# An attention stage rebuilt as a three-batch pipeline, ahead of a mixture of experts

## The chip, the cores and the metric

The kernel runs on one core of a Trainium2 chip. A core has five engines that run their own instruction streams and wait for each other on semaphores: TensorE (PE in the rows; PEld is its weight load), VectorE (DVE), ScalarE (ACT), GpSimd (POOL) and SyncE (SP, which here only starts DMAs). TensorE multiplies into PSUM, from which VectorE and ScalarE read. The metric is the device time of one execution in microseconds (us); the median of three runs of the kernel before is 616.43 us.

## The reference, cut to what matters

Sixteen batches of 128 tokens with 256 features pass through a gated cross attention with 8 heads of 32 features, and then through a layer of 8 experts of which each token takes its best 2.

```
x = x + tanh(g_xattn) * attention(layernorm(x), ctx, ctx, mask)
    # q, k, v = products with Wq, Wk, Wv plus biases; w = q.k / sqrt(32)
    # w = where(mask == 0, -1e10, w); softmax over keys; times v; product with Wo plus bias
h = layernorm(x)
bids = sigmoid(h @ conf_w.T + conf_b) * wealth
# the 2 best experts of each token, weighted by the softmax of their 2 bids
x = x + tanh(g_ffn) * sum over the 2 experts of weight * (silu(h @ gate) * (h @ up)) @ down
```

## The kernel before

The program has two stages. The attention stage (`phase_a`) takes the sixteen batches one by one. It normalises a batch, projects queries, keys and values, computes scores and probabilities, adds the attended values to x, normalises again, picks each token's two experts and scatters every token's row into the regions of its two experts in a buffer in HBM. The expert stage (`phase_b`) then walks over the experts' blocks of 128 rows, 39 in this execution. It starts once the attention stage has ended on every engine.

Nothing in the attention stage is scheduled by the program: each engine has a function `step(k)` whose lines are its order for good, and a wait in one of them holds all that stands behind it on that engine. One step works on several batches at once: in step k TensorE computes scores of batch k (L512), turns the probabilities of batch k-1 (L526) and multiplies them with the values (L539), and makes the output product of batch k-2 (L502) and the expert confidences of batch k-2 (L556). Routing of batch k-3 follows. Steps 0 to 5 and 12 to 18 are written out, those between are a loop.

The lines that the prediction speaks of: VectorE reads scores out of PSUM and applies the mask (L687) that it has prepared from the integers (L670), then takes the largest score of each row (L700). ScalarE takes the eight exponentials (L449). GpSimd divides the probabilities by their sums (L357), and the divided ones are turned (L526). A first GpSimd operation of each normalisation is the reciprocal root (L332). ScalarE makes the normalised rows, two copies each for the second normalisation (L427). `split_piece` (L324) is GpSimd's share in preparing the first expert's weights: two pieces at the start and two in steps 16 and 18. `L639` clears a weight buffer once, near the start. GpSimd starts the scattering DMAs (L379), two for a batch.

## Time and profile before

| What | Value |
|---|---|
| runs | 615.16, 616.43, 616.95 us |
| profiled execution, first to last instruction | 615.2 us |
| attention stage, until GpSimd's first work for the experts | 221.58 us |
| expert stage, the rest | 393.62 us |
| mean granted TensorE clock in the two stages (1.00 is 2.4 GHz) | 0.83 and 0.98 |
| TensorE, VectorE, ScalarE, GpSimd busy in the attention stage | 154.7, 159.0, 117.2, 116.7 us |

The profile gives no duration of its own for the profiled execution beyond its span of 615.2 us; the runs lie from 0 to 1.8 us above that. In the rows below a number of the form 128x256 is partitions by elements. A 32-bit product stands as two instructions, so `x8` are four products. The clock column gives the share of full speed that was granted: 0.50 is 1.2 GHz and 1.00 is 2.4 GHz.

### The profile page before, as it was taken

What the parts mean: (1) busy time and instruction counts of PE and PEld (TensorE: products, weight loads), DVE (VectorE), ACT (ScalarE), POOL (GpSimd) and SP (SyncE); (2) the same over time, 40 slices, a digit from 0 to 9 for tenths busy, and PEclk for the clock granted to TensorE, in tenths of its full rate; (3) what the DMA queues carried; (4) which work ended last, traced back from release to release, by engine and by line L of the source; (5) the groups of instructions that cost most, each with busy time, mean ns of one, the idle gap of its engine ahead of it and who ended that gap; (6) DMA issues with size and microseconds to landing.
All of it is one profiled execution on the core that took longest, in us unless ns stands there. A gap on an engine that the chain in (4) does not pass through costs nothing.

```text
span 615.2 us, 12658 instructions
## 1 busy us (share of the span) xinstructions
PE 524.8 (85%) x3139; PEld 428.8 (70%) x3140; DVE 334.1 (54%) x904; ACT 273.0 (44%) x684; POOL 250.8 (41%) x320
## 2 busy tenths in 40 slices
PE   3787887878777129898999999999899999999992
PEld 3566666666565127786888888888778888888881
DVE  5687878778875627849333433334943333333331
ACT  1775555657555128757233332334843233232320
POOL 3655554555644515838312212123771212212212
PEclk9997968879975559999999999999999999999997
DMA  8431211121200049767211111116411111111111
GB/s 298 176 136 57 74 53 56 56 65 51 67 27 35 34 147 315 268 207 269 34 26 26 26 29 31 26 26 187 155 27 32 28 26 26 27 33 26 26 26 17
DMA packets 26584, 49.93 MB, mean 81 GB/s; under 512 B 3392, under 2 KB 22848, under 8 KB 24512
## 3 DMA queue, kind: packets, MB, share of 16 engines
q1 hardware_dynamic: 17968, 32.57, 15.6%
q0 software_dynamic: 7296, 9.47, 8.9%
q10 hardware_dynamic: 1296, 7.61, 4.0%
q8 instruction: 9, 0.15, 0.1%
q14 instruction: 15, 0.12, 0.1%
HBM read 36.89 MB, written 12.75 MB: 81 GB/s over the span
## 4 chain that ended last, share of the span: by engine, by line
PE 57%; issue 2%; DVE 1%; DMA 1%; ACT 1%; POOL 0%; DVEq 0%; SPq 0%; POOLq 0%; ACTq 0%
PE ps_g L884 18%; PE ps_u L884 17%; PE ps_y L900 10%; PE ps_t L890 5%; PE ps_y L899 5%; PE ps_x L874 1%; PE ps_y L902 1%; DMA out<-y_out,ids 1%; DVE meta L1030 1%; DVE x_lo L1032 1%; ACT x_hi L958 1%; DMA xb<-expert_rows 0%; POOL out L1086 0%; POOL y_out L1102 0%; DVEq L950 0%
## 5 line engine op out<-in xcount | busy, mean ns | idle before, releaser
L1037 DVE TENSOR_TENSOR act_s<-silu,ps_u 128x512 f32<-128x512 f32 x76 | 52.2, 687 | 176.4 <-ACT silu L962 176.4
L962 ACT ACTIVATE silu<-ps_g 128x512 f32<-128x512 f32 x76 | 45.5, 598 | 190.6 <-PE ps_u L884 190.5
L900 PE MATMUL ps_y<-w_dn,a_hi 128*128 (+1 forms) x312 | 117.4, 405 | 1.0 <-DVE y_ring L1048 1.0
L1101 POOL CAST ids<-meta 128x1 int32 x39 | 10.2, 261 | 200.9 <-DVE y_ring L1048 191.2
L899 PE MATMUL ps_y<-w_dn,a_lo 128*128 (+1 forms) x273 | 79.6, 291 | 0.0
L1086 POOL DMA_INDIRECT out<-y_out,ids x40 | 64.4, 1609 | 30.7 <-POOL y_out L1102 30.4
L884 PE MATMUL ps_g<-w_hi,x_hi 128*128 128x512 f32 x152 | 62.2, 409 | 8.0 <-DVE x_lo L1032 8.0
L900 PEld LDWEIGHTS ps_y<-w_dn,a_hi 128*128 128x128 f32 x312 | 58.8, 188 | 9.7 <-DVE y_ring L1048 1.2
L884 PE MATMUL ps_g<-w_hi,x_lo 128*128 128x512 f32 x152 | 60.9, 401 | 0.0
L884 PE MATMUL ps_u<-w_hi,x_hi 128*128 128x512 f32 x152 | 60.8, 400 | 0.0
L884 PE MATMUL ps_g<-w_lo,x_hi 128*128 128x512 f32 x152 | 60.4, 397 | 0.0
L884 PE MATMUL ps_u<-w_lo,x_hi 128*128 128x512 f32 x152 | 60.3, 397 | 0.0
L884 PE MATMUL ps_u<-w_hi,x_lo 128*128 128x512 f32 x152 | 60.2, 396 | 0.0
L379 POOL DMA_INDIRECT expert_rows<-rows,pos x32 | 32.7, 1021 | 59.7 <-DVE rows L726 51.3
L899 PEld LDWEIGHTS ps_y<-w_dn,a_lo 128*128 128x128 f32 x273 | 51.3, 188 | 1.8
L1041 DVE TENSOR_TENSOR a_lo<-ps_t,a_hi 128x512 fp32r<-128x512 f32 x77 | 52.5, 681 | 0.1
L117 POOL TENSOR_TENSOR w_dn<-raw,w_dn 128x1024 fp32r<-128x1024 f32 x16 | 42.9, 2688 | 22.3 <-ACT w_dn L113 22.3
L449 ACT ACTIVATE pr<-sc_s,ntop 128x128 f32<-128x128 f32 x128 | 49.5, 390 | 3.3 <-DVE ntop L701 3.0
L890 PE MATMUL ps_t<-ident,act_s 128*128 128x128 f32 x308 | 46.2, 272 | 0.0
L966 ACT ACTIVATE a_hi<-ps_t 128x512 fp32r<-128x512 f32 x77 | 46.2, 599 | 0.0
L890 PEld LDWEIGHTS ps_t<-ident,act_s 128*128 128x128 f32 x308 | 37.3, 141 | 5.2
L884 PEld LDWEIGHTS ps_g<-w_hi,x_hi 128*128 128x128 f32 x152 | 28.9, 190 | 16.6 <-DVE x_lo L1032 10.7
(135 smaller groups left out, 1039.0 us busy)
## 6 DMA issues: line engine op xcount, KB each, us to landing
raw<-in_w_experts SPq DMA_DIRECT2D x8, 2048.0 KB, 8.4
raw<-in_w_experts ACTq DMA_DIRECT2D x7, 1024.0 KB, 5.4
xb<-expert_rows SPq DMA_DIRECT2D x39, 129.0 KB, 2.1
x_all<-in_x SPq DMA_DIRECT2D x16, 128.0 KB, 2.4
ctx_s<-in_ctx_t SPq DMA_DIRECT2D x16, 128.0 KB, 2.2
out<-x SPq DMA_DIRECT2D x16, 128.0 KB, 1.8
expert_rows<-pad_rows SPq DMA_DIRECT2D x8, 129.0 KB, 2.5
mask_s<-in_mask SPq DMA_DIRECT2D x16, 64.0 KB, 1.8
```

The lines of the kernel that those rows point to most:

```text
L117: eng.tensor_tensor(lo, src, hi.bitcast(F32), ALU.subtract).then_inc(done, 1)
L379: pool.indirect_dma_start(xs[:, :], bass.IndirectOffsetOnAxis(ap=pos[:, q, j:j + 1].bitcast(U32), axis=0), rows[:, q, j, :], None).then_in ...
L449: ins = act.activation(pr[:, p, h, :], sc_s[:, p, h, :], ACT.Exp, bias=ntop[:, p, h:h + 1], scale=SCALE, accum_out=rsum[:, p, h:h + 1])
L884: ins = pe.matmul(bank[:, :], x_part[:, kk, :], w_part[:, at:at + CH], start=(i == 0), stop=(i == len(passes) - 1))
L890: ins = pe.transpose(ps_t[c][:, n * P:(n + 1) * P], act_s[c][:, n * P:(n + 1) * P], ident[:, :])
L899: pe.matmul(ps_y2[:, 0:DM], a_lo[c][:, n, :], w[:, 0:DM], start=False, stop=False)
L900: ins = pe.matmul(ps_y2[:, :], a_hi[c][:, n, :], w, start=(k == 0), stop=(k == KI - 1))
L962: act.activation(silu[c][:, :], ps_g[c][:, :], ACT.Silu).then_inc(silu_ok, 1)
L966: act.activation(a_hi[c][:, :, :].rearrange("p k s -> p (k s)"), ps_t[c][:, :], ACT.Copy).then_inc(a_hi_ok, 1)
L1037: dve.tensor_tensor(act_s[c][:, :], silu[c][:, :], ps_u[c][:, :], ALU.mult).then_inc(act_ok, 1)
L1041: dve.tensor_tensor(a_lo[c][:, :, :].rearrange("p k s -> p (k s)"), ps_t[c][:, :], a_hi[c][:, :, :].rearrange("p k s -> p (k s)").bitcast( ...
L1086: pool.indirect_dma_start(out[:, :], bass.IndirectOffsetOnAxis(ap=ids[:, 0:1].bitcast(U32), axis=0), y_out[:, :], None, compute_op=ALU.add ...
```

## The change

The attention stage is written anew; the expert stage and the data are the same but for the packing of biases. A step now spans three batches: scores of batch k, turning, value product and output product of batch k-1 (before: k-2), second normalisation and confidences of batch k-2. All twenty steps are written out.

- Mask: GpSimd turns the integers of two batches into 0 or a very large negative number once per pair. TensorE writes that into PSUM with a product by the identity (`masks`), and the scores are added on top (`scores`). VectorE's copy of the scores and its mask operation are gone; `tops` and the exponentials read PSUM.
- Normalisation: the probabilities stay undivided. The reciprocal sums are spread to 256 columns on VectorE (`sums_wide`), turned on TensorE, copied by ScalarE, and multiplied with the value product as VectorE takes it out of PSUM (`attended`).
- Both layer normalisations are applied on VectorE (`norm_1`, `norm_2`) and no longer on ScalarE. GpSimd keeps the reciprocal root.
- Biases of the output product and of the confidences, and the value bias folded into the first of them, become a 16-bit product of TensorE. VectorE builds its operand in step 0 by a chain of ten operations (`biases`), behind which the clearing of the weight buffer now stands.
- Routing works on two batches at a time: `choose` in even steps, `weigh_up` and four scattering DMAs in odd steps.
- The four pieces of the first expert's weights are prepared in steps 4, 6, 8 and 10.

```diff
-        for k in range(6):
-            step(k, k % 2)
-        with eng.Fori(3, B // 2 - 2) as i:
-            for p in range(2):
-                step(2 * i + p, p)
-        for k in range(B - 4, B + 3):
-            step(k, k % 2)
...
-                    pool.tensor_tensor(pr[:, q, heads, :], pr[:, q, heads, :],
-                                       rinv[:, q, heads].unsqueeze(2).to_broadcast([P, H // 2, S]), ALU.mult)\
-                        .then_inc(pr_ok, 1)
...
-                act.activation(rows[:, p, :, 0:DM], x1[:, p, :].unsqueeze(1).to_broadcast([P, 2, DM]), ACT.Identity,
-                               bias=nm2[:, p:p + 1], scale=rstd2[:, p:p + 1]).then_inc(xn2_ok, 1)
...
-                front.mark(dve.tensor_scalar(open_s[:, :], mask_s[:, p, :], 0.0, OPEN, ALU.not_equal, ALU.mult))
...
-                    ins = dve.scalar_tensor_tensor(
-                        sc_s[:, p, KD * j:KD * j + KD, :], open_s[:, :].unsqueeze(1).to_broadcast([P, KD, S]), -MASKED,
-                        bank[j][:, 0:KD * S].rearrange("p (m s) -> p m s", m=KD), ALU.add, ALU.min)
-                ins.then_inc(sc_ok, 1)
...
+        def rstd_2(b):
+            pool.wait_ge(var2, b + 1)
+            pool.tensor_tensor(rstd2[:, b % 2:b % 2 + 1], mv2[:, b % 2, 1:2], minus_half[:, 0:1], ALU.pow)\
+                .then_inc(pow2_ok, 1)
...
+        def masks(b):
+            after(pe, exp_ok, 2 * b)
+            pe.wait_ge(mask_ok, b // 2 + 1)
+            for j in range(4):
+                pe.matmul(ps_s[:, j, 0:KD * S].rearrange("p (m s) -> p m s", m=KD), ident_b[:, :],
+                          mask_b[:, b // 2 % 2, b % 2, :].unsqueeze(1).to_broadcast([P, KD, S]), start=True, stop=True,
+                          skip_group_check=True)
...
+            pe.wait_ge(qk_ok, b + 1)
+            for m in range(KD):
+                for j in range(4):
+                    ins = pe.matmul(ps_s[:, j, m * S:(m + 1) * S], qk_t[32 * j:32 * j + 32, b % 2, m, :],
+                                    qk_t[32 * j:32 * j + 32, b % 2, KD + m, :], start=False, stop=True,
+                                    skip_group_check=True)
+            ins.then_inc(s_ps, 1)
...
+            if is_row(k - 1):
+                pe.wait_ge(exp_ok, 2 * k - 1)
+                after(pe, rt_ok, k - 1)
+                weights_turned(k - 1, 0, ps_t0, t0_ps)
             if is_row(k - 2):
...
-                    ins = pe.matmul(ps_y, att_t[:, kk, :], wo_s[:, kk, :], start=(kk == 0), stop=(kk == KD - 1))
-                ins.then_inc(y_ps, 1)
+                pe.wait_ge(xn2_ok, k - 1)
...
+        def norm_1(b):
+            dve.wait_ge(pow1_ok, b // 2 + 1)
+            after(dve, xt_ps, b - 1)
+            s, p = b // 2 % 2, b % 2
+            dve.tensor_scalar(xn[:, p, :], x_all[:, b, :], mv1[:, s, p, 0:1], rstd1[:, s, p:p + 1], ALU.subtract,
+                              ALU.mult).then_inc(xn_ok, 1)
...
+        def tops(b):
+            dve.wait_ge(s_ps, b + 1)
+            dve.tensor_reduce(ntop[:, b % 2, :], ps_s[:, :, 0:KD * S].rearrange("p j (m s) -> p j m s", m=KD), AX_X,
+                              ALU.max, negate=True).then_inc(ntop_ok, 1)
...
+        def attended(b):
+            dve.wait_ge(rt_ok, b + 1)
+            dve.wait_ge(att_ps, b + 1)
+            dve.tensor_tensor(att_t[:, :, :], ps_att, rinv_t[:, :].rearrange("p (m s) -> p m s", m=KD), ALU.mult)\
+               .then_inc(att_ok, 1)
...
+        def norm_2(b):
+            r, p = b // 2 % ROWS_RING, b % 2
+            dve.wait_ge(pow2_ok, b + 1)
+            if p == 0:
+                after(dve, rows_st[r], 64 * (b // 2 // ROWS_RING))
+            dve.tensor_scalar(rows[:, r, p, :, 0:DM], x1[:, b % X1_RING, :].unsqueeze(1).to_broadcast([P, 2, DM]),
+                              mv2[:, p, 0:1], rstd2[:, p:p + 1], ALU.subtract, ALU.mult).then_inc(xn2_ok, 1)
...
+        def biases():
+
+            c = Chain(dve, dve_end, 0)
+            dve.wait_ge(bias_ps, 1)
+            dve.wait_ge(const_pool, 15)
+            c.mark(dve.tensor_tensor(bias_f[:, 0:DM], ps_y, vectors_s[:, 0:DM], ALU.add))
...
+            c.done(dve.tensor_tensor(bias_f[:, :], bias_r[:, :], bias_p[1][:, :], ALU.subtract))
+            c.done(dve.tensor_copy(bias_p[2][:, :], bias_f[:, :]))
+            c.done(dve.tensor_scalar(bias_w[:, :], bias_p[0][:, :], ident[:, 0:1], None, ALU.mult))
+            c.done(dve.scalar_tensor_tensor(bias_w[:, :], bias_p[1][:, :], ident[:, 1:2], bias_w[:, :], ALU.mult, ALU.add))
+            dve.scalar_tensor_tensor(bias3[:, :], bias_p[2][:, :], ident[:, 2:3], bias_w[:, :], ALU.mult, ALU.add)\
+               .then_inc(const_dve, 1)
+            dve.memset(w_dn[:, 1, :, :, :].bitcast(F32), 0.0).then_inc(dn_split, 1)
+            dve.sem_inc(const_dve, 1)
...
+        def step(k):
+            front = choose(front_pair(k)) if front_pair(k) is not None else 9 * (lambda: None,)
+            back = weigh_up(back_pair(k)) if back_pair(k) is not None else 8 * (lambda: None,)
+            if is_row(k - 2):
+                norm_2(k - 2)
+            back[1]()
+            front[0]()
             if is_row(k):
```

How VectorE's order changes in a step. Before, in a written-out step, it goes from the queries and keys of batch k (`qk_t`) by residual (`x`), mask (`open_s`) and scores (`sc_s`) to the values (`v_s`):

```order
L651 TENSOR_TENSOR qk_t<-ps_qk,bqk_s 128x512
L656 RECIPROCAL rinv<-rsum 128x8
L590 MAX best<-bids 128x8
L664 SCALAR_TENSOR_TENSOR x<-ps_ay,tanh_g,x_res 128x256
L594 MAX_INDEX best_i<-best,bids 128x8
L670 TENSOR_SCALAR open_s<-mask_s 128x128
L675 BN_STATS stats<-x 128x6
L678 BN_AGGR mv<-stats 128x2
L681 TENSOR_SCALAR mv<-mv 128x1
L687 SCALAR_TENSOR_TENSOR sc_s<-open_s,bank 128x256 x4
L598 CAST best_f<-best_i 128x8
L695 TENSOR_TENSOR v_s<-ps_qk,vectors_s 128x256
```

Now, from the largest scores of batch 2 (`ntop`) to the queries and keys of batch 3; from step 4 on, small operations of the routing stand in between:

```order
L644 TENSOR_REDUCE ntop<-ps_s 128x8
L667 SCALAR_TENSOR_TENSOR x<-bank,tanh_g,x_all 128x256
L673 BN_STATS stats<-x 128x6
L619 BN_STATS stats<-x_all 128x6
L677 BN_AGGR mv<-stats 128x2
L623 BN_AGGR mv<-stats 128x2
L681 TENSOR_SCALAR mv<-mv 128x1
L688 TENSOR_SCALAR rows<-x,mv,rstd 128x2x256
L633 TENSOR_SCALAR xn<-x_all,mv,rstd 128x256
L649 RECIPROCAL rinv<-rsum 128x8
L654 COPY rinv_w<-rinv 128x256
L639 SCALAR_TENSOR_TENSOR qk_t<-bank,bqk_c 128x512
```

Mask and scores are gone from VectorE. Both normalisations (`rows` of batch k-2 and `xn` of batch k) now stand in its order between the statistics and the queries and keys.

VectorE at the start of the stage. Before:

```order
L621 BN_STATS stats<-x_all 128x6
L627 BN_AGGR mv<-stats 128x2
L631 TENSOR_SCALAR mv<-mv 128x1
L639 MEMSET w_dn 128x4096
L621 BN_STATS stats<-x_all 128x6
L627 BN_AGGR mv<-stats 128x2
L631 TENSOR_SCALAR mv<-mv 128x1
L621 BN_STATS stats<-x_all 128x6
L627 BN_AGGR mv<-stats 128x2
L631 TENSOR_SCALAR mv<-mv 128x1
L643 TENSOR_SCALAR bo_g<-vectors_s,tanh_g 128x256
L651 TENSOR_TENSOR qk_t<-ps_qk,bqk_s 128x512
```

Now, from the largest scores of batch 0:

```order
L644 TENSOR_REDUCE ntop<-ps_s 128x8
L795 TENSOR_TENSOR bias_f<-bank,vectors_s 128x256
L796 COPY bias_f<-vectors_s 128x8
L797 CAST bias_p<-bias_f 128x264
L798 TENSOR_TENSOR bias_r<-bias_f,bias_p 128x264
L799 CAST bias_p<-bias_r 128x264
L800 TENSOR_TENSOR bias_f<-bias_r,bias_p 128x264
L801 CAST bias_p<-bias_f 128x264
L802 TENSOR_SCALAR bias_w<-bias_p,ident 128x264
L803 SCALAR_TENSOR_TENSOR bias_w<-bias_p,ident,bias_w 128x264
L804 SCALAR_TENSOR_TENSOR bias<-bias_p,ident,bias_w 128x264
L806 MEMSET w_dn 128x4096
```

The clearing of `w_dn` moves from the wait for the first loads to behind the first scores, and ten operations on the biases come ahead of it.

TensorE in a step without routing slots. Before, from the scores (`qk_t`) to the queries (`xn_t` with `w_keys_s`):

```order
L512 MATMUL bank<-qk_t 128x128 x8
L518 MATMUL ps_qk<-w_rest_s,ctx_s 128x256 x2
L526 MATMUL ps_pt<-ident,pr 128x128 x8
L468 MATMUL bank<-ident,xn 128x128 x2
L539 MATMUL ps_ay<-pr_t,v_s 32x128 x8
L544 MATMUL bank<-oh,ltri 128x8
L545 MATMUL bank<-oh_sum,ones 128x8
L468 MATMUL ps_pt<-ident,rows 128x128 x2
L480 MATMUL ps_qk<-ctx_s,w_keys_s 128x128 x4
L556 MATMUL bank<-w_rest_s,xn_t 128x8 x2
L557 MATMUL bank<-vectors_s,ones_row 128x8
L496 MATMUL ps_qk<-xn_t,w_keys_s 128x128 x4
```

Now, from the confidences' bias product to the queries:

```order
L559 MATMUL bank<-bias,ones 128x8
L561 MATMUL bank<-w_rest_s,xn_t 128x8 x2
L544 MATMUL bank<-bias,ones 128x256
L546 MATMUL bank<-w_rest_s,att_t 128x256 x2
L481 MATMUL bank<-ctx_s,w_keys_s 128x128 x4
L486 MATMUL bank<-w_rest_s,ctx_s 128x256 x2
L517 MATMUL bank<-ident,pr 128x128 x4
L473 MATMUL bank<-ident,rows 128x128 x2
L502 MATMUL ps_s<-mask_b,ident_b 128x256 x4
L473 MATMUL bank<-ident,xn 128x128 x2
L517 MATMUL bank<-ident,pr 128x128 x4
L494 MATMUL bank<-xn_t,w_keys_s 128x128 x4
```

Keys and values are now next to each other, and between the value product (`w_rest_s,ctx_s`) and the queries stand two groups of turned probabilities (`pr`), the turned rows of two normalisations and the new mask products (`ps_s<-mask_b`). The product with the turned probabilities comes behind the queries.

## Rows read from the trace of the kernel before

**Rows 1.** Busy time by stretch (one fast step, one slow): PE, PEld, DVE, ACT, POOL, clock, DMA.
```profile
38.18:47.38 9.20, 8.01 (x77) 6.18 (x76) 8.37 (x37) 6.49 (x24) 4.79 (x9) 1.00 0.17 53
47.38:62.84 15.46, 12.00 (x78) 9.38 (x77) 10.97 (x39) 8.18 (x30) 9.08 (x13) 0.69 0.21 65
```

**Rows 2.** Timeline of TensorE, the scores (L512): start, length, engine, line, operation.
```profile
20.64 0.73 PE L512 MATMUL bank<-qk_t 32*128 32x128 f32 x16 [0.79 <-DVE qk_t L651]
...
154.86 0.73 PE L512 MATMUL bank<-qk_t 32*128 32x128 f32 x16
165.64 0.73 PE L512 MATMUL bank<-qk_t 32*128 32x128 f32 x16
...
179.88 0.73 PE L512 MATMUL bank<-qk_t 32*128 32x128 f32 x16
```

**Rows 3.** The same timeline: value product (L518) and the next keys product (L480).
```profile
97.56 1.13 PE L518 MATMUL ps_qk<-w_rest_s,ctx_s 128*128 128x256 f32 x4
104.49 2.01 PE L480 MATMUL ps_qk<-ctx_s,w_keys_s 128*128 128x128 f32 x8
...
155.51 1.13 PE L518 MATMUL ps_qk<-w_rest_s,ctx_s 128*128 128x256 f32 x4
162.04 1.06 PE L480 MATMUL ps_qk<-ctx_s,w_keys_s 128*128 128x128 f32 x8
```

**Rows 4.** Timeline of VectorE and GpSimd around the mask preparation (L670).
```profile
12.81 0.22 DVE L670 TENSOR_SCALAR open_s<-mask_s 128x128 f32<-128x128 int32 x1
...
97.94 2.45 DVE L670 TENSOR_SCALAR open_s<-mask_s 128x128 f32<-128x128 int32 x1
98.25 2.04 POOL L357 TENSOR_TENSOR pr<-pr,rinv 128x512 f32<-128x512 f32 x2
```

**Rows 5.** Groups by line, 0 to 230 us: count, busy us, mean ns; then idle before.
```profile
L449 ACT ACTIVATE pr<-sc_s,ntop 128x128 f32<-128x128 f32 x128 | 49.5, 390 | 3.3 <-DVE ntop L701 3.0
...
L700 DVE TENSOR_REDUCE top<-sc_s 128x8 f32<-128x1024 f32 x16 | 19.4, 1212 | 0.0
...
L332 POOL TENSOR_TENSOR rstd<-mv,minus_half 128x1 f32<-128x1 f32 x32 | 18.1, 564 | 16.7 <-DVE mv L681 11.0 <-DVE mv L631 5.8
...
L651 DVE TENSOR_TENSOR qk_t<-ps_qk,bqk_s 128x512 f32<-128x512 f32 x16 | 11.1, 691 | 10.2 <-PE ps_qk L496 9.0 <-issue 0.9
...
L664 DVE SCALAR_TENSOR_TENSOR x<-ps_ay,tanh_g,x_res 128x256 f32<-128x256 f32 x16 | 7.7, 483 | 5.4 <-PE ps_ay L502 4.7 <-issue 0.3
...
L675 DVE BATCH_NORM_STATS2 stats<-x 128x6 f32<-128x256 f32 x16 | 6.7, 416 | 0.0
...
L402 ACT ACTIVATE xn_t<-bank 128x256 f32<-128x256 f32 x16 | 6.1, 381 | 2.1 <-PE bank L468 1.8
...
L639 DVE MEMSET w_dn<- 128x4096 f32 x1 | 3.5, 3472 | 0.8 <-issue 0.8
...
L678 DVE BATCH_NORM_AGGREGATE mv<-stats 128x2 f32<-128x6 f32 x16 | 2.9, 182 | 1.6
...
L643 DVE TENSOR_SCALAR bo_g<-vectors_s,tanh_g 128x256 f32<-128x256 f32 x1 | 0.4, 353 | 0.0
```

**Rows 6.** Timeline of TensorE in a step at full clock, four of its products.
```profile
141.97 0.51 PE L556 MATMUL bank<-w_rest_s,xn_t 128*128 128x8 f32 x4
...
142.72 1.16 PE L496 MATMUL ps_qk<-xn_t,w_keys_s 128*128 128x128 f32 x8
...
143.72 1.03 PE L502 MATMUL ps_ay<-w_rest_s,att_t 128*128 128x256 f32 x4
...
161.79 0.41 PE L468 MATMUL ps_pt<-ident,rows 128*128 128x128 f32 x2
```

**Rows 7.** Timeline of GpSimd at the end of the attention stage.
```profile
213.97 0.98 POOL L379 DMA_INDIRECT expert_rows<-rows,pos  x1 [2.78 <-DVE rows L726]
215.26 0.96 POOL L379 DMA_INDIRECT expert_rows<-rows,pos  x1 [0.30 <-issue]
221.58 0.31 POOL L1090 MEMSET y_out<- 128x256 f32 x1 [5.37 <-POOLq L119]
```

More of the change, by code:

```diff
@@ L462, in _, with turned @@
+        for k in STEPS:
+            step(k)
     @block.tensor
     def _(pe):
-        pe.wait_ge(const_pool, 12)
-        def transposed(dst, src, done):
+        pe.wait_ge(const_pool, 11)
+        def turned(dst, src, done):
             for kk in range(KD):
@@ new lines, in weights_turned, with sums_turned @@
+        def weights_turned(b, half, bank, done):
+            for n in range(HALF):
+                ins = pe.transpose(bank[:, n * S:(n + 1) * S], pr[:, b % 2, half * HALF + n, :], ident[:, :])
+            ins.then_inc(done, 1)
+        def sums_turned(b):
+            pe.wait_ge(rinv_ok, 2 * b + 2)
+            after(pe, xnt_ok, min(b + 2, B))
+            for m in range(KD):
+                ins = pe.transpose(ps_rt[:, m * P:(m + 1) * P], rinv_w[:, m * P:(m + 1) * P], ident[:, :])
+            ins.then_inc(rt_ps, 1)
@@ new lines, in step @@
+                    ins.then_inc(bias_ps, 1)
+                values(k)
+            if is_row(k - 1):
+                pe.wait_ge(exp_ok, 2 * k - 1)
+                after(pe, rt_ok, k - 1)
+                weights_turned(k - 1, 0, ps_t0, t0_ps)
+            if is_row(k - 2):
+                pe.wait_ge(xn2_ok, k - 1)
+                after(pe, ez_ok, k - 2)
+                turned(ps_x2t, rows[:, (k - 2) // 2 % ROWS_RING, k % 2, 0, :], x2t_ps)
+            if back_pair(k) is not None:
+                slots(back_pair(k))
@@ new lines, in step @@
+            if is_row(k):
+                if k == 0:
+                    pe.wait_ge(const_pool, 12)
+                masks(k)
+                pe.wait_ge(xn_ok, k + 1)
+                after(pe, t0_ok, k)
+                turned(ps_xt, xn[:, k % 2, :], xt_ps)
+            if is_row(k - 1):
+                pe.wait_ge(exp_ok, 2 * k)
+                after(pe, x2t_ok, k - 1)
+                weights_turned(k - 1, 1, ps_t1, t1_ps)
+            if is_row(k):
+                queries(k)
+            if is_row(k - 1):
+                sums_turned(k - 1)
+                attended(k - 1)
@@ L564, in _, with stats_1 @@
+            if is_row(k):
+                scores(k)
+            if is_row(k - 2):
+                confidence(k - 2)
+            if is_row(k - 1):
+                attention_out(k - 1)
+        for k in STEPS:
+            step(k)
+        pe.wait_ge(dve_end, 10)
+        pe.matmul(ps_slot[:, 0:E], ones[:, :], run[:, 0, :], start=True, stop=True).then_inc(counts_ps, 1)
     @block.vector
     def _(dve):
-        def all_bids(b):
-            chain = Chain(dve, dve_route, 7 * b)
-            def sums():
-                dve.wait_ge(ez_ok, b + 1)
-                chain.mark(dve.tensor_scalar(bids[:, :], ez[:, :], 1.0, None, ALU.add))
+        def stats_1(b):
+            dve.wait_ge(x_ld[b % LD_RING], 16 * (b // LD_RING + 1))
+            after(dve, norm1, 2 * b)
+            dve.bn_stats(stats[:, 0, :], x_all[:, b, :]).then_inc(norm1, 1)
@@ L635, in _ @@
[L635 to L647 removed]
+                c.wait()
@@ L728, in step @@
-            for part in bid:
-                part()
-        over_batches(dve, step)
-        dve.wait_ge(pos_ok, B)
+                sums(k - 1)
+            front[2]()
+            back[3]()
+            if is_row(k - 1):
+                sums_wide(k - 1)
+            if is_row(k):
+                if k == 0:
+                    dve.wait_ge(const_dve, 1)
+                queries_keys(k)
+            front[3]()
+            back[4]()
+            if is_row(k - 1):
+                attended(k - 1)
@@ L734, in _ @@
+            front[8]()
+            if is_row(k - 1):
+                moments_2(k - 1)
+            if is_row(k + 2):
+                moments_1(k + 2)
+            if is_row(k - 1):
+                variance_2(k - 1)
+            if k % 2 == 1 and is_row(k + 1):
+                variances_1((k + 1) // 2)
+        for k in STEPS:
+            step(k)
+        base = 9
+        dve.wait_ge(weigh, WEIGH * NP)
         dve.sem_inc(dve_end, 1)
-        chain = Chain(dve, dve_end, 1)
+        chain = Chain(dve, dve_end, base + 1)
```

797 lines of the change are left out of this document (399 added, 398 removed).

## The prediction

> **What bounds the kernel now.** I read the windows by stage first: the attention stage takes 221.6 us and the expert stage 393.6 us. The change leaves the second alone, so I count it as before. Then I read the timeline of TensorE at one operation, the scores, since one group of them is made per step: their starts give the length of every step [rows 2]. From batch 1 to batch 15 they run from 20.64 to 179.88, that is 14 steps in 159.2 us, 11.4 on average. They are of two kinds. Nine take 8.3 to 10.8 us (154.86 to 165.64 is the longest), and five take 14.2 to 15.5 (165.64 to 179.88 is one) [rows 2]. The windows of a fast and a slow neighbour show the difference [rows 1]: in the fast step the granted clock is 1.00, 2.4 GHz, in the slow one 0.69 on average, because most of it runs at 1.2 GHz. TensorE is busy 8.0 of 9.2 us and 12.0 of 15.5.
>
> What did TensorE do before the clock fell? I looked at the stretch from the end of the value product to the start of the next keys product. In it there are only turned tiles, short products of 32 partitions or columns, and waits. There are fifteen such stretches. Ten of them, 3.2 to 5.4 us long, kept 2.4 GHz; the longest of these is 156.64 to 162.04 [rows 3]. Five, of 5.8 to 6.9 us, each ended at 1.2 GHz; the shortest is 98.69 to 104.49, and the keys product behind it takes 2.01 us instead of 1.06 [rows 3].
>
> Why is that stretch so long? VectorE and GpSimd stand in it. The mask preparation, 0.22 us when GpSimd rests, takes 2.45 us at 97.94, and it ends when GpSimd has finished the two divisions of the probabilities (98.25 plus 2.04) [rows 4]. Everything behind it on VectorE, the scores' copy among it, is late by that, and TensorE waits for that copy.
>
> **The change, term by term.** I measure three stretches: up to the scores of batch 1, the fourteen steps, and from the scores of batch 15 to GpSimd's first work for the experts.
>
> *The fourteen steps.* I take the end of a batch's scores as 0 and follow the chain of one step. TensorE makes the confidences (0.51 [rows 6]), the bias product (about 0.1, an estimate: a quarter of a 32-bit product of that width, with four such records in 1.13 [rows 3]) and the output product (1.03 [rows 6]): done at 1.65. VectorE has by then its 1.21 us maximum behind it [rows 5] and goes on with residual 0.48, two statistics of 0.42, two aggregations of 0.18 and one small operation of about the same [rows 5]; some of them overlap, so I put the variance at 3.6. GpSimd's root takes 0.56 [rows 5], with 0.3 for both handovers as an estimate: 4.45. Then `norm_2` on VectorE. A scalar operation of 256 columns took 0.353 [rows 5]; 512 columns are 0.6 by that (bounds 0.35 and 0.71): 5.05. TensorE turns the rows (0.41 [rows 6]), makes the masks, and turns `xn` (0.41). The mask products do not occur before. Four one-pass products of 256 columns lie between nothing, if they fall in a wait, and the 1.13 us of four records of the value product [rows 3]; I take 0.45, nearer to the lower end, as 16-bit operands need one pass instead of two records for a product. That gives 6.4. ScalarE's copy 0.38 [rows 5] with a handover: 6.85. Queries 1.16 [rows 6]: 8.0. VectorE's queries and keys 0.69 [rows 5]: 8.75. Beside that TensorE turns the sums (0.41) and makes the value product, of the same 32-row kind as the scores with their 0.73 [rows 2], to about 9.0. Scores 0.73: 9.7. Small routing operations that now stand ahead of the maximum or the residual add 0.15: 9.85 us. The exponentials are beside this chain: 1.26 plus 8 times 0.39 [rows 5] is 4.4, before the 5.05 of `norm_2`. TensorE's work fits too: 8.0 busy in a fast step [rows 1], less one bias product and plus masks, bias and two turned tiles, is below 9.
>
> *The lock.* GpSimd's divisions are gone, and with them the 2.45 us stall. But `norm_1` and `norm_2` were on ScalarE and are now VectorE scalar operations of the kind that stood still in [rows 4], in the chain itself. Right behind `norm_2`'s root GpSimd does a second root (0.56 [rows 5]) or the mask of a pair, and in every second step four DMA starts, 1.29 apart [rows 7], which run for 5 us. A stall costs between 0 and 2.2 (2.45 less 0.22). I take 0.45 per step, near one root.
>
> The Trainium skill has a rule that speaks against this edit: SBUF — State Buffer, section "Who interferes with whom", says that scalar operations, copies and casts of VectorE can take a port pair shared with GpSimd, and that the second to come then waits for the whole instruction of the first. The stall of [rows 4] agrees. By the rule each of the two normalisations and the spreading copy could wait behind every DMA start, which would be rival two below.
>
> *The clock.* The stretch that mattered is now from the value product, done at about 3.6 in the chain (1.65 plus keys and values at 1.0 each [rows 3]), to the queries at 6.85: 3.3 us, with the mask products in it; 3.8 with the lock. That is as short as the shortest of the ten that kept 2.4 GHz. So I count all steps at full clock, and what is late next is the chain above.
>
> *Steps 4, 6, 8 and 10* also carry a rounded weight piece on ScalarE behind the exponentials, ahead of the copy that frees the bank for `xn`: 0.6 each, 2.4 in all. So the steps take 14 times 10.3 plus 2.4, 146.6 us, against 159.2: 12.6 less.
>
> *The start.* The scores of batch 0 come about 1 us later, as the first normalisation now waits for the second batch's x (0 to 2), at 14.0. Behind their maximum (16.0) VectorE does ten bias operations, taken at 0.35 to 0.48 each with a small gap [rows 5], 4.4 together, and then the clearing of 3.47 [rows 5], which before lay in the wait for the first loads. Statistics of batch 2 bring it to 24.6, and only then can it normalise batch 1. TensorE waits for that, so I take 1.2 GHz for what follows: turned at 25.5, copied 25.9, queries of 2.0 at 28.0, queries and keys 28.8. Scores of batch 1 at 28.8 instead of 20.64: 8.2 more.
>
> *The end.* Before, the scores of batch 15 start at 179.88 [rows 2] and GpSimd's first work for the experts at 221.58 [rows 7]: 41.7. Now the exponentials end 5.3 after the start, the last turned tiles at 7, the attended values are taken out at 9, the output product (at 1.2 GHz) ends at 11, residual, statistics and root at 13.1. Normalising, turning and confidences end at 16.4. Choosing for two batches, nine kinds of small operations, takes 2.4, slots and positions 2.1: 20.9. GpSimd then starts four DMAs instead of two, from 21.8, 1.29 apart [rows 7], to 27.2, and 5.3 later (216.22 to 221.58 [rows 7]) the experts begin: 32.5. That is 9.2 less.
>
> *The sum.* 8.2 - 12.6 - 9.2 = -13.6. The profiled execution's span is 615.2 and the median of the runs 616.4; from the span 601.6, from the median 602.8. I say 603.
>
> **The rivals.**
>
> One, slower: the clock keeps falling. For it speaks that turned tiles and short products fill the new stretch as they did the old, and that a late `norm_2` lengthens it. Against it, 3.3 to 3.8 us is far from 5.8. A slow step cost 15.46 against 9.20 of its neighbour [rows 1], at most 6.3, and on average some 5. Five falls give 25 more, 628. The forecast's gain of 13.6 is used up at the third fall, so this rival decides from there. Chance 0.11.
>
> Two, the lock: steps 11.2 long, as one DMA start of 1 us is waited for in each. For it speaks that VectorE now has three such operations per step, against it that every second step has no DMA start. 0.9 more over 14 steps is 12.6: 615.4, and the cases around it lie on both sides of no change. At the upper bound of 2.2 in each step it would be 627. Chance 0.17.
>
> Three, shorter steps: no lock, a start without the fall of the clock, 9.4 as in the fast step of [rows 1]. 12.6 and 2 less: 588. Chance 0.17.
>
> Four, the change does not reach its target because GpSimd's queue holds: a root of the next batch stands behind the four DMA starts. They begin about 4.9 into an odd step and end 0.7 into the next, and the root is wanted at 3.6; 2.9 us of slack are against it. If they began 3 us late it would add about 0.3 in seven steps: 605, inside the forecast.
>
> **How the numbers follow.** Forecast with rival four 0.55, 596 to 611; rival three 0.17; two 0.17; one 0.11. A measurement of this kernel can tell about 0.3% from no change, 1.85 us. Faster: 0.55 and 0.17, and half of rival two: 0.81. Same: a third of rival two, 0.05. Slower: rival one with the rest, 0.14. The range leaves out half of rival one and half of rival three with a little of two: 588 to 620.
>
> **What would show it.** In the profile after: scores about 10.3 us apart with none above 12, a granted clock of 1.00 from batch 2 to 15, and at most 4 us from the value product to the queries. The scores of batch 1 start near 29, and 32 us lie between the last scores and the experts. `norm_2` near 0.6 us means no lock; 1 us or more speaks for rival two. Five steps above 14 us at 1.2 GHz would make the prediction wrong; so would a GpSimd root that starts late behind the DMA starts, or an expert stage that is not 393 to 395 us.

## The result and the profile after

The changed kernel takes 586.44 us (median of four runs, 586.08 to 586.51) against 616.69 for the kernel before: a ratio of 0.9488, 95% interval 0.9461 to 0.9515. The forecast was 603 and its range began at 588, so the time lies outside the range, on the fast side. The profiled span is 584.3 us instead of 615.2.

Windows of the kernel after, from the scores of batch 1 to those of batch 15, then one step with a weight piece, one without, the end of the attention stage, and the expert stage (columns as in [rows 1]):

```profile
31.86:158.66 126.80, 113.58 (x1132) 92.27 (x1128) 94.43 (x315) 81.84 (x331) 50.27 (x58) 1.00 0.21 69
58.05:67.64 9.59, 8.36 (x84) 6.63 (x83) 8.44 (x28) 6.52 (x25) 4.18 (x4) 1.00 0.18 56
67.64:76.57 8.93, 7.97 (x84) 6.60 (x80) 6.14 (x23) 5.59 (x23) 3.95 (x5) 1.00 0.21 70
158.66:190.68 32.02, 10.41 (x78) 7.48 (x76) 12.71 (x70) 5.94 (x27) 13.02 (x14) 0.61 0.18 62
190.68:584.30 393.62, 369.82 (x1922) 306.83 (x1922) 175.59 (x303) 155.79 (x277) 134.11 (x136) 0.98 0.32 80
```

The same window of the kernel before, from batch 1 to batch 15, which was not shown yet:

```profile
20.64:179.88 159.24, 128.82 (x1052) 102.03 (x1053) 124.58 (x473) 96.83 (x351) 87.05 (x135) 0.87 0.23 76
```

Three differences make up the result. The scores of batch 1 start at 31.86 instead of 20.64 [rows 2]: 11.2 lost. The fourteen steps take 126.8 instead of 159.24, at a granted clock of 1.00 instead of 0.87: 32.4 won. From the last scores to GpSimd's first work for the experts it is 32.02 instead of 41.7 [rows 2, 7]: 9.7 won. Together 30.9, which is the difference of the two spans; the expert stage, 393.62, is the same to the hundredth.

The steps are even now: ten of 8.61 to 8.96, four with a weight piece of 9.58 to 9.60. Here is one of the ten in the timeline of the kernel after: TensorE from the value product (L486, which makes the values from the context) over the turned rows (L473), the masks (L502), the turned `xn` and the queries (L494) to the scores (L510), which answers to [rows 3, 6], with VectorE's two normalisations (L688, L633) and GpSimd's two roots between them, in order of time.

```profile
107.69 1.03 PE L486 MATMUL bank<-w_rest_s,ctx_s 128*128 128x256 f32 x4
...
108.91 0.57 POOL L338 TENSOR_TENSOR rstd<-mv,minus_half 128x1 f32<-128x1 f32 x1 [5.38 <-DVE mv L681]
109.45 0.73 POOL L334 TENSOR_TENSOR rstd<-mv,minus_half 128x2 f32<-128x2 f32 x1
109.52 0.55 DVE L688 TENSOR_SCALAR rows<-x,mv,rstd 128x512 f32<-128x512 f32 x1 [0.53 <-POOL rstd L338]
110.12 0.44 PE L473 MATMUL bank<-ident,rows 128*128 128x128 f32 x2 [0.96 <-DVE rows L688]
110.22 0.43 DVE L633 TENSOR_SCALAR xn<-x_all,mv,rstd 128x256 f32<-128x256 f32 x1
110.39 0.60 PE L502 MATMUL ps_s<-mask_b,ident_b 128*128 128x256 bf16 x4
110.83 0.38 PE L473 MATMUL bank<-ident,xn 128*128 128x128 f32 x2
...
111.68 1.16 PE L494 MATMUL bank<-xn_t,w_keys_s 128*128 128x128 f32 x8
...
113.63 0.73 PE L510 MATMUL ps_s<-qk_t 32*128 32x128 f32 x16
```

From the end of the value product (108.72) to the queries it is 2.96 us; over the steps 2.6 to 3.5. TensorE's only real wait is the 0.96 for `norm_2`. And `norm_2` takes 0.55, beside GpSimd's second root of two columns, which doesn't hold it.

### The profile page after: what moved, and what is told of

The parts are those of the page before. It is cut to its first block, busy times and chain, and to the rows that moved or that the text cites. A ratio compares the mean times of both kernels' runs of the same rounds, so it can differ in the third digit from the quotient of the medians.

```text
span 584.3 us, 12035 instructions
## 1 busy us (share of the span) xinstructions
PE 509.2 (87%) x3223; PEld 418.8 (72%) x3224; DVE 295.6 (51%) x714; ACT 250.9 (43%) x660; POOL 203.6 (35%) x232
## 4 chain that ended last, share of the span: by engine, by line
PE 60%; issue 2%; DVE 1%; DMA 1%; ACT 1%; POOL 0%; DVEq 0%; SPq 0%; POOLq 0%; ACTq 0%
PE ps_g L1018 19%; PE ps_u L1018 18%; PE ps_y L1034 11%; PE ps_t L1024 5%; PE ps_y L1033 5%; PE ps_x L1008 1%; PE ps_y L1036 1%; DVE meta L1164 1%; DMA out<-y_out,ids 1%; DVE x_lo L1166 1%; ACT x_hi L1092 1%; DMA xb<-expert_rows 0%; POOL out L1220 0%; POOL y_out L1236 0%; DVEq L1084 0%
## 5 line engine op out<-in xcount | busy, mean ns | idle before, releaser
L1235 POOL CAST ids<-meta 128x1 int32 x39 | 10.2, 261 | 200.6 <-DVE y_ring L1182 198.2
L406 ACT ACTIVATE pr<-ps_s,ntop 128x128 f32<-128x128 f32 x128 | 45.1, 378 | 14.8 <-DVE ntop L644 14.8
L338 POOL TENSOR_TENSOR rstd<-mv,minus_half 128x1 f32<-128x1 f32 x16 | 9.0, 563 | 93.3 <-DVE mv L681 93.3
```

What stands on the lines that cost most here:

```text
L406: ins = act.activation(pr[:, b % 2, h, :], ps_s[:, j, m * S:(m + 1) * S], ACT.Exp, bias=ntop[:, b % 2, h:h + 1], accum_out=rsum[:, b % 2, ...
L1235: pool.tensor_copy(ids[:, :], meta[:, bass.ds(at(), 1), 1:2].rearrange("p a b -> p (a b)")).then_inc(ids_ok, 1)
```

## The experiments

### Which stall was it? The mask preparation in another form, and in another place

[rows 4] put the stall of the kernel before down to one VectorE instruction that meets GpSimd's divisions. A row of GpSimd's timeline just ahead of those divisions belongs beside them:

```profile
97.27 0.96 POOL L379 DMA_INDIRECT expert_rows<-rows,pos  x1 [0.30 <-issue]
```

The mask preparation starts at 97.94, inside this DMA start and 0.31 ahead of the divisions; with its 0.22 us alone it would have ended before them. So the DMA start, which ends at 98.23, probably held it first, and the divisions behind it for the rest. In three of the five slow steps the mask preparation starts inside a DMA start in this way; all five end 0.09 to 0.10 behind the divisions. The first attempt changes the form of the instruction.

```diff
- dve.tensor_scalar(open_s, mask_s, 0.0, OPEN, ALU.not_equal, ALU.mult)
+ dve.tensor_tensor(open_s, mask_s, open_c, ALU.mult)      # open_c: a tile filled with OPEN
```

> The kernel before, with one instruction in another form: the mask preparation (mask different from zero, times a large number) is a product of two tensors instead of a scalar operation; its result is the same. Theory (stall and clock): the 2.45 us stall behind GpSimd's divisions is gone, no stretch from the value product to the next keys product is longer than 4.7 us, the clock is 1.00 in every step, and the fourteen steps take 130 to 136 us instead of 159: the time falls from 616 to 588 to 593. Rival (the gain of the change is less work and a shorter chain, the clock only goes with it): the operation is 0.2 us either way, the five slow steps stay, 612 to 617.

Measured: 617.59 us, ratio 0.9987 (0.9957 to 1.0017). The premise, which the theory and the rival shared, failed: the new form stands still as well. The group of the instruction in this kernel, its mean behind the bar:

```profile
L673 DVE TENSOR_TENSOR open_s<-mask_s,open_c 128x128 f32<-128x128 int32 x16 | 22.1, 1383 | 0.0
```

In the kernel before the same group has a mean of 1230 ns. So this run says nothing on the clock, but something on the stall: it isn't bound to scalar operations. The Trainium skill, SBUF — State Buffer, section "Who interferes with whom", says so too: a VectorE instruction with two inputs in SBUF takes its second through the port that it shares with GpSimd. The trace agrees, with the 1383 ns.

The second attempt leaves the form and moves the instruction.

```diff
+ front.mark(dve.tensor_scalar(open_s, mask_s, ...))       # moved up
  dve.wait_ge(exp_ok, k)
  dve.reciprocal(rinv, rsum).then_inc(rinv_ok, 1)          # releases the divisions
  ...
- front.mark(dve.tensor_scalar(open_s, mask_s, ...))
```

> The kernel before, with VectorE's mask preparation moved ahead of the reciprocal that releases GpSimd's divisions; the result is the same. Theory (stall, stretch, clock): it now runs before the divisions start, in 0.2 to 0.3 us, the scores are copied 2.2 us earlier in the steps where it stood still, no stretch from the value product to the next keys product lasts over 4.7 us, and the clock is 1.00 in most or all steps: fourteen steps in 130 to 140 us instead of 159, 590 to 597. Rival A (another VectorE operation meets the divisions in its place, as the two-tensor form did): 612 to 617, and a mean over 1 us at another line. Rival B (the stall goes, but the clock falls all the same): the slow steps stay at 13 us or more, 605 to 612.

Measured: 592.92 us, ratio 0.962 (0.9601 to 0.9639); the theory holds (its longest stretch is 4.79 us, a little above the 4.7 that was put). The group of the instruction by line, then the fourteen steps and the expert stage in windows:

```profile
L656 DVE TENSOR_SCALAR open_s<-mask_s 128x128 f32<-128x128 int32 x16 | 3.9, 243 | 0.0
```

```profile
20.57:153.84 133.27, 116.29 (x1052) 90.24 (x1053) 109.95 (x472) 92.49 (x350) 84.97 (x133) 1.00 0.28 89
195.67:590.70 395.03, 371.26 (x1922) 307.79 (x1922) 175.11 (x303) 155.79 (x277) 134.17 (x136) 0.98 0.32 79
```

The mean falls from 1230 to 243 ns, 15.8 us over sixteen instructions; the steps get 26.0 shorter, none is above 10.5, and the clock is 1.00. What is more than the stall itself, 10.2, goes to the clock; this share is a subtraction, as the run takes both away together. In the kernel before, the five slow steps are the five whose mask preparation took 2.03 to 2.75 us, and no other took over 1.68. So one moved instruction gives 24.5 of the 30.9 us of the span. The rest of the rewrite nets 6.4: against this run its start loses 11.3 (31.86 to 20.57), its steps win 6.5 (133.27 to 126.8), its end wins 9.8 (41.83 to 32.02), and 1.4 lie in the expert stage, where the code is the same.

### The divisions put back into the kernel after

```diff
  if is_row(k - 1):
+     pool.wait_ge(rinv_ok, 2 * k - 1)
+     2 x pool.tensor_tensor(div_a, div_a, div_b.to_broadcast(...), ALU.mult)   # 128x512, unused
      rstd_2(k - 1)
```

> The kernel after, with GpSimd's two divisions of each step put back as work whose result nobody reads: two products of 128x512 behind the reciprocal, about 1.04 us each, ahead of the root. Theory (what counts is which VectorE operation meets GpSimd's work): only the spreading copy of the reciprocals waits, some 2.1 us, as it does already in the four steps with weight pieces, and it has that slack; the clock stays 1.00, steps grow by 0 to 0.4, 586 to 592. Rival (divisions on GpSimd cost a step their time wherever they fall): 2 us or more per step, above 614.

Measured: 595.24 us, ratio 0.9606 (0.9549 to 0.9664), 8.8 slower than the kernel after; both expectations missed. Ten steps stay at 8.7 to 9.6, but four, those that begin with the scores of batches 6, 8, 10 and 12, take 11.2 to 11.4. Timeline of GpSimd, VectorE and TensorE in one of these:

```profile
139.70 2.17 POOL L375 TENSOR_TENSOR div_a<-div_a,div_b 128x512 f32<-128x512 f32 x2
...
140.01 0.77 DVE L729 TENSOR_TENSOR gap<-best 128x2 f32<-128x2 f32 x1
...
141.20 0.70 DVE L740 TENSOR_TENSOR oh_b<-oh 128x16 bf16<-128x16 f32 x1
...
144.44 0.44 PE L482 MATMUL bank<-ident,rows 128*128 128x128 f32 x2 [1.89 <-DVE rows L697]
...
146.05 2.08 PE L503 MATMUL bank<-xn_t,w_keys_s 128*128 128x128 f32 x8
```

In these steps the scatter of the step before holds the divisions until 139.70. There two routing operations of 0.15 us, with two inputs in SBUF, stand still for 0.5 to 0.6 each; residual, variance, root and `norm_2` come late by most of that, TensorE waits 1.89 instead of 0.96, and the queries run at 1.2 GHz (2.08 instead of 1.16). The theory had named one VectorE operation that meets the divisions; what counts is every one that does.

### The length of the stretch

One or three products of 128x512 on GpSimd between variance and root:

```diff
  pool.wait_ge(var2, b + 1)
+ n x pool.tensor_tensor(late, late, late, ALU.mult)        # n = 3, n = 1
  pool.tensor_tensor(rstd2, mv2, minus_half, ALU.pow)
```

> The kernel after, with three products of 128x512 on GpSimd (about 1.05 us each, result unused) between the variance and the second root of each step, so that norm_2 comes 3.2 us later and the stretch from the value product to the queries grows from 3.0 to about 6.2 us. Theory (a long stretch without dense products lets the clock fall): each step is 3.2 longer by the delay and 2 to 5 longer by the clock, which is below 0.85 over the fourteen steps; 586 plus 48 plus 30 to 70, 664 to 704. Rival (the real mask products inside the stretch hold the clock, whatever its length): clock 1.00, steps 12.3, 632 to 638.

> The kernel after with one product of 128x512 on GpSimd (about 1.05 us, result unused) between the variance and the second root of each step, so that the stretch from the value product to the queries is some 4.1 us instead of 3.0. Theory now (the kernel after holds its clock by a narrow margin, as the steps with divisions showed, where 4.0 us with the mask products in it ended at 1.2 GHz): each step is 1.1 longer by the delay and some 1.3 by the clock, 11.3 us, 616 to 626, clock over the steps 0.83 to 0.92. Rival (the prediction's reading, that stretches of up to 5.4 us keep 2.4 GHz): steps 10.0, 600 to 605, clock 1.00.

Measured with three: 658.11 us. Fourteen steps in 190.43 at a clock of 0.85, 13.6 each. That is neither number: the clock falls, as the theory says, but it costs about 1.3 us a step (13.6 less 9.06 and 3.2), not 2 to 5. Measured with one: 607.29 us; the rival is nearer. Twelve of the fourteen steps are 1.0 to 1.1 longer, by the delay alone; two neighbours take 11.4 and 11.5. Each of the two kernels ran once. Here are the queries of a good step and of the first long one, two steps later, with the value products ahead of them:

```profile
116.33 1.03 PE L492 MATMUL bank<-w_rest_s,ctx_s 128*128 128x256 f32 x4
...
121.44 1.16 PE L500 MATMUL bank<-xn_t,w_keys_s 128*128 128x128 f32 x8
...
136.99 1.03 PE L492 MATMUL bank<-w_rest_s,ctx_s 128*128 128x256 f32 x4
...
142.10 2.07 PE L500 MATMUL bank<-xn_t,w_keys_s 128*128 128x128 f32 x8
```

4.08 us behind the value product TensorE still runs at 2.4 GHz in the first, and 4.08 behind it at 1.2 GHz in the second, with the same products in between. So near this length the same step goes either way, and the prediction's comparison of 3.3 to 3.8 with 5.8 gave the change more room than it has.

### The mask products left out

```diff
- for j in range(4): pe.matmul(ps_s[:, j], ident_b, mask_b.to_broadcast(...), start=True, ...)
- ... scores: start=False
+ ... scores: start=True
```

> The kernel after without the four mask products of each step (the mask is left out of the scores; the scores write instead of adding). Theory: they stand on the chain with 0.44 us, so a step gets that much shorter, 8.6 instead of 9.06 on average, clock 1.00 as the stretch only gets shorter: 579 to 582. Rival (these products are what keeps the clock up in the stretch): the clock falls in some steps, which then take 12 us or more, and the time is above 590.

Measured: 590.79 us, ratio 0.9546 (0.9488 to 0.9603). By the medians that is 4.4 slower than with them; the intervals of the two ratios overlap, but the fourteen steps of the profile are longer too, 131.05 against 126.8. The theory had 579 to 582 and falls, for two reasons. First, the steps without a weight piece don't get shorter from batch 5 to batch 14 (8.98 to 9.06 where the kernel after has 8.93 to 8.96; one more has 9.38, as it begins at 1.2 GHz). Timeline of one, VectorE's normalisation and TensorE's turned `xn`:

```profile
93.83 0.43 DVE L629 TENSOR_SCALAR xn<-x_all,mv,rstd 128x256 f32<-128x256 f32 x1
...
94.52 0.41 PE L473 MATMUL bank<-ident,xn 128*128 128x128 f32 x2 [0.35 <-DVE xn L629]
```

The turned `xn` now waits for `norm_1`, which VectorE does behind `norm_2` and which the masks had covered. Their 0.44 us and that operation lie side by side. Second, three of the four piece steps fall to 1.2 GHz in the queries, 3.48, 3.50 and 3.74 us behind the value product; the fourth, also 3.48, does not. With the masks in it a stretch of 3.48 to 3.49 kept 2.4 GHz in all four piece steps. The rival is right in that: without the masks the clock falls where the stretch is longest. Its steps of 12 us did not come; these three take 10.6 to 11.0.

### The start

```diff
  stats_1(0); moments_1(0)
+ dve.memset(w_dn, 0.0)                # was behind the ten bias operations
- if k == 0: biases()                  # behind tops(0)
+ if k == 1: biases()                  # behind norm_1(1)
- rstd_1(0); additive_mask(0)          # GpSimd
+ additive_mask(0); rstd_1(0)
```

The product for the bias row also moves behind the first scores.

> The kernel after with another start: the clearing of the weight tile right behind the first batch's statistics, the ten bias operations behind the normalisation of batch 1 instead of ahead of it, the product for the bias row behind the first scores, and on GpSimd the first mask ahead of the first root. Theory (the start's loss is VectorE's queue): scores of batch 0 at 14.5 to 15.5 instead of 16.31, of batch 1 at 24 to 26 instead of 31.86, the rest as in after: 578 to 581. Rival (GpSimd, ScalarE or TensorE hold batch 1 as long: the first exponentials end at 21.5 and the masks wait for them): scores of batch 1 not before 29, 584 to 587.

Measured: 579.06 us, ratio 0.9388 (0.9368 to 0.9408), 7.4 faster than the kernel after. Scores of batch 0 and batch 1 in TensorE's timeline:

```profile
15.25 0.73 PE L510 MATMUL ps_s<-qk_t 32*128 32x128 f32 x16 [0.86 <-DVE qk_t L640]
...
23.67 0.73 PE L510 MATMUL ps_s<-qk_t 32*128 32x128 f32 x16
```

31.86 has become 23.67, a little earlier than the theory's 24 to 26, and the steps are as before (126.54 for 126.8). Of the 8.2 us, 1.1 are won ahead of the scores of batch 0, where TensorE's bias product and GpSimd's root no longer stand in the way, and 7.1 between the scores of batch 0 and 1. There TensorE waited 5.31 for `norm_1` in the kernel after and waits for it no more. So VectorE's queue was the larger part of the start's loss; the edits were made together, and no run separates them.

### The weight pieces, and who comes first

First ScalarE's rounding alone is moved, from behind the exponentials to ahead of them.

```diff
  turned_1(k - 1); sums_turned(k - 1)
+ round_piece(...)                     # k = 4, 6, 8, 10
  confidence(k - 2); exponents(k, 0); exponents(k, 1)
- round_piece(...)
```

> The kernel after, with ScalarE's rounding of a weight piece in steps 4, 6, 8 and 10 moved from behind the exponentials to ahead of them (behind the copy of the turned sums). Theory (the 0.64 to 0.75 us of these steps are ScalarE's rounding ahead of the copy that frees the bank for the turned xn): the four steps become 8.9 like the others, 583 to 584. Rival (it is GpSimd's 2.35 us rest of the piece, which holds VectorE's spreading copy): they stay at 9.6, 586 to 587.

Measured: 586.21 us, and the four steps take 9.44 to 9.49 instead of 9.58 to 9.60. The rival is right but for 0.13. (The stretch to the queries does shorten, from 3.48 to about 3.0 us, but the path by the spreading copy holds the next scores nearly as long.) VectorE and GpSimd in such a step:

```profile
81.90 2.36 POOL L116 TENSOR_TENSOR w_lo<-raw,w_hi 128x1024 fp32r<-128x1024 f32 x1
...
82.40 2.00 DVE L654 COPY rinv_w<-rinv 128x256 f32<-128x256 f32 x1
```

The spreading copy, 0.29 us elsewhere, ends when GpSimd ends, and the queries' copy and the turned sums are late by what is left of that. Then, with the new start, both halves of a piece go to the odd steps, GpSimd's ahead of the scatter.

```diff
  rstd_2(k - 1); rstd_1((k + 1) // 2)
+ split_piece(...)                     # k = 3, 5, 7, 9
  scatter(back_pair(k))
```

> The kernel after with the other start (as in the run before it) and with the four weight pieces moved to steps 3, 5, 7 and 9: rounded by ScalarE ahead of the exponentials, the rest taken by GpSimd right behind the root and ahead of the scatter. Theory (the 0.64 to 0.75 us of a piece step are VectorE's spreading copy, which stands still behind GpSimd's 2.36 us rest): GpSimd has now only the second root before it and no mask, so the rest runs 1.1 us earlier in the step, the copy still waits for part of it but is done before the queries end, and the four steps become 9.0 to 9.1: 576 to 578. Rival (ScalarE's rounding has a part, or the scatter that now starts 2.4 us later holds the next root): 579 to 581.

Measured: 588.96 us, 9.9 slower than with the new start alone; the theory and the rival both fall. The four steps take 11.65 to 12.2:

```profile
88.47 2.34 POOL L116 TENSOR_TENSOR w_lo<-raw,w_hi 128x1024 fp32r<-128x1024 f32 x1
...
88.57 2.38 DVE L634 TENSOR_SCALAR xn<-x_all,mv,rstd 128x256 f32<-128x256 f32 x1
...
91.01 0.69 PE L473 MATMUL bank<-ident,xn 128*128 128x128 f32 x2 [1.66 <-DVE xn L634]
...
92.34 1.91 PE L494 MATMUL bank<-xn_t,w_keys_s 128*128 128x128 f32 x8
```

GpSimd begins 0.10 us ahead of `norm_1`, which then stands still for all of it; TensorE idles 1.66 and does the queries at 1.2 GHz. This is the lock of the prediction's rival two, behind a weight piece instead of a DMA start, and with the clock on top: 3 us a step.

The next run changes the order of a step as well, so that `norm_1` of the next batch is done in VectorE's wait for the queries.

```diff
  sums_wide(k - 1)
+ norm_1(k + 1)                        # statistics one step earlier
  queries_keys(k)
  # TensorE: masks(k) ahead of the turned rows; ScalarE: values(k) ahead of norm_2_turned(k - 2)
```

> As the run with the pieces in odd steps, and with the order of a step changed: batch statistics one step earlier, so that the first normalisation of the next batch can stand in VectorE's wait for the queries instead of behind the second normalisation; the mask products ahead of the turned rows, in TensorE's wait; ScalarE's copy of the value product ahead of that of the turned rows. Theory (masks and the first normalisation lie side by side on the way to the turned xn, either alone holds it, so that only both moved together shorten a step): 0.3 to 0.45 per step, clock 1.00, 569 to 573. Rival A (moved ahead of the wait, the mask products no longer hold the clock up in the rest of the stretch): slow steps of 10 to 11 us, above 576. Rival B (the exponentials or ScalarE's copies hold the turned xn): no change against the run with pieces moved, 575 to 578.

Measured: 588.40 us, outside the 569 to 573 of the theory. Steps without a piece take 8.71 to 8.74 (the last 9.04) where the run before has 8.95 to 8.98 in its later ones, 0.2 less (0.3 to 0.45 expected). The time lies above 576, as rival A said, but not for its reason. The piece steps are as bad, 12.0 to 12.1, but another instruction stands still in them:

```profile
87.48 2.34 POOL L116 TENSOR_TENSOR w_lo<-raw,w_hi 128x1024 fp32r<-128x1024 f32 x1
...
87.55 2.56 DVE L690 TENSOR_SCALAR rows<-x,mv,rstd 128x512 f32<-128x512 f32 x1 [0.69 <-POOL rstd L338]
```

Now it is `norm_2`, 0.07 us too late. "Issue order, not op shape, decides who blocks", says the same section of the Trainium skill; this pair of runs agrees, and so does the form that changed nothing in the first experiment.

Last, with the changed order kept, the pieces go where VectorE has work that mostly doesn't meet GpSimd: in steps 1 to 4, ahead of the second root.

```diff
+ split_piece(k - 1)                   # k = 1 to 4
  rstd_2(k - 1)
```

> As the run with the changed order of a step, but with the four weight pieces in steps 1 to 4: rounded by ScalarE ahead of the exponentials, the rest taken by GpSimd ahead of the second root, where VectorE has the maximum, the residual and the statistics and (in steps 1 to 3) no routing. Theory (a piece costs a step only where GpSimd's 2.36 us begin just ahead of a normalisation or of the spreading copy): no step above 9.3, the others 8.7 as in the run before; the scores of batch 1 to 15 in 122 to 124 us, 573 to 577. Rival (the pieces hold GpSimd's root, or the first piece comes too late for the start): a step of 10 us or more among the first five, 578 to 584.

Measured: 576.72 us, ratio 0.9333 (0.9304 to 0.9362), the fastest kernel of this study; its interval lies below those of the kernel after and of the new start alone. The fourteen steps in one window, and from VectorE's timeline an operation of the only long one:

```profile
23.89:146.99 123.10, 110.36 (x1131) 91.26 (x1127) 85.17 (x311) 80.93 (x331) 50.90 (x57) 1.00 0.25 85
```

```profile
51.95 1.30 DVE L722 TENSOR_TENSOR gap<-best 128x2 f32<-128x2 f32 x1
```

Twelve steps take 8.70 to 8.75, the last 9.03. Step 4, the first with routing, takes 9.43 (the theory said none above 9.3), and there a routing operation of 0.15 us stands behind the fourth piece.

## Why the prediction was wrong in its size, point by point

- **What bounds it, and the clock.** Right, with the cause now shown: moving the stalled instruction alone took out the slow steps. All fourteen steps run at 2.4 GHz, with stretches of 2.6 to 3.5 us where the sum had 3.3 to 3.8. The reasoning behind it was looser than it looked. Length alone doesn't settle the clock: the kernel before kept it over 5.4 us once [rows 3], steps with the masks lost it behind 3.94 (with the divisions put back) and 4.08, and steps without them lost it behind 3.5. So 3.3 to 3.8 against 5.8 left rival one less far off than I thought; that the clock held was in part luck.
- **The fourteen steps: the term that failed.** 146.6 was forecast and 126.8 came; that is 19.8 less, where the whole span came 17.3 below the 601.6 of the sum; the start took 3.0 back, and the end gave 0.5. The order of the links was right, their lengths were not: the chain was 0.91 us a step too long and the lock 0.45, which over fourteen steps is 19.0 of the 19.8. From the end of the scores (105.42 in the step shown) the output product ends at 1.55 (1.65 forecast), the root at 4.06 (4.45, with 0.3 for two handovers that measured 0.07 and 0.04), `norm_2` at 4.65 (5.05), the turned `xn` at 5.79 (6.4), the queries at 7.42 (8.0), and the next scores start at 8.21, not 9.0. They end at 8.94 where 9.85 was put. Of these 0.91 us, 0.39 are gone by the root's end and 0.61 by the turned `xn`: handovers, and products that overlap in the pipeline where I had laid them end to end (the turned rows have a record of 0.44, and the next product starts 0.27 behind their start). The 0.15 for routing operations lies in waits.
- **The lock.** 0.45 a step was charged, next to nothing came: `norm_2` has 0.55 beside the small root, 0.73 in the other steps, where the mask of a pair begins just behind it, 0.63 in the mean. The scatter's DMA starts cost the normalisations nothing because both normalisations start ahead of them. The spreading copy does start inside one, and mostly waits for its end (0.57 us instead of 0.29), but TensorE takes it up only behind the queries, 1.2 us later in the step shown (111.51 to 112.68). So the lock is real, only not on the path here; with one GpSimd operation placed otherwise it cost 3 us a step.
- **The masks.** 0.45 was the right length and the wrong place: `norm_1`, which my chain left out, lies beside them. Instead they help to hold the clock: at 3.48 to 3.49 us it held in four of four steps with them, at 3.48 to 3.74 in one of four without, in one profile each.
- **The weight pieces.** 0.6 each, for which no row was given; measured 0.62 to 0.67 over the neighbouring steps. The reason given was only part of it: ScalarE's rounding does lengthen the stretch by 0.5, but taking it out wins only 0.13, as the spreading copy stands still behind GpSimd's part of the piece at the same time. The chain had left that path out.
- **The start.** 28.8 forecast, 31.86 measured. Scores of batch 0 came at 16.31 instead of 14.0: I had left out that TensorE now makes the product for the bias row (1.91 us at 1.2 GHz, from 9.75) and the masks ahead of the first queries, and that the first mask stands behind the root in GpSimd's queue (another 0.24 of waiting). From there to batch 1 it was 15.55 against 14.8 in the sum; the bias operations and the clearing are in it as priced (18.25 to 26.39, 8.1 us for the 7.9 of the sum), and in the run with another start, which moves both, this part takes 8.42.
- **The end.** 32.5 forecast, 32.02 measured, partly by luck. Routing is done earlier than put (20.3 us behind the last scores instead of 20.9), but at the end eight DMA starts stand in a row and not four: the last four wait for those of the pair before and begin at 22.1 where 21.8 was put.
- **Rivals and range.** Rival three (no lock, short steps, 588) was the case that happened, at steps of 9.06 for its 9.4 but without its early start. It had 0.17 and its time set the low end; as the chain was laid end to end, the range should have gone below it. Rival four did not occur: the four starts behind the step shown end at 115.23, and the next root begins at 117.66, released by VectorE.

## What to carry to other kernels

Where two engines share a way into the buffer, list for each long operation of the one every operation of the other that can start within it, small ones too, and see which comes first; here a lead of 0.07 or 0.10 us was enough for a stall of 2 us and a step 3 us longer. A stall that delays the next dense products is paid twice if the clock falls with it, so the cheapest cure can be to move the stalled instruction ahead of what releases the other engine: that alone gave four fifths of this rewrite. And a rewrite's start and end are worth a sum of their own: here the start had lost a third of what the steps gained, and a few moved lines gave most of it back.

## What the runs showed of the chip

- A VectorE product with two inputs in SBUF stands still behind GpSimd as a scalar operation does: 1383 ns in the mean for one, 1230 for the other, 243 when it is out of the way. Routing operations of 0.15 to 0.17 us, on 2 to 16 columns, did too (0.77, 0.70, 1.30).
- A GpSimd DMA start can hold a VectorE copy until it ends. Of the six spreading copies of the kernel after that start inside a DMA start, five end 0.08 to 0.09 us behind its end, with 0.52 to 0.57 us instead of 0.29; the sixth takes 0.28. What sets the sixth apart is open. The timeline of one:

```profile
110.33 1.10 POOL L355 DMA_INDIRECT expert_rows<-rows,pos  x1
...
110.94 0.57 DVE L654 COPY rinv_w<-rinv 128x256 f32<-128x256 f32 x1
```

- The granted clock went both ways behind the same products: 4.08 us behind a value product it was still 2.4 GHz in one step and 1.2 GHz in another of the same run. What decides between the two is open; no run here separates it.
